# Gate product of an AdaLN feed-forward by Strassen's seven block products, with the down weights parked in DRAM

## The edit

The gate product takes two batches as a block matrix: two halves of the 512 inputs by two batches, against two halves of the inputs by pairs of 128-row blocks of the weights. Seven block products with summed operands replace eight; 24 steps `n` (pair of batches `i`, weight part `part`) of 84 matmuls stand in place of 48 chunks of 48. The summed weights are formed in the head by matmuls with signed identity blocks, in six rounds at batches 9 to 14, where three rounds of transposes stood at batches 9 to 11; ACT makes their high part, DVE the low part. The differences of the activations are formed on DVE (`combine`), their high parts on ACT (`upper_m`), their low parts on DVE (`lower_m`). Three of the products accumulate on a PSUM bank pair after ACT has copied what it held (`first_copy`, `u2_copy`, `u4_copy`), and DVE adds banks and copies into the four result quadrants while it takes the signed maximum (`sums`); the absolute maximum is one more pass (`largest`). The quantization of the 16 batches is split between DVE (4) and ACT (12). Finished down weights are not kept in SBUF during the gate stage: each slice is finished in a staging buffer, stored to `wdn_scr`, and loaded back at the start of the up stage. The loops of the gate stage are unrolled, and the adapter's down weights have two buffers instead of three. The up and down products are as before.

```diff
+NSG = B // 2 * NG
...
+    wdn_scr = nc.dram_tensor("wdn_scr", (2, P, NSL * SL), F16).ap()
...
+        z_bank, w_bank, x_bank, y_bank = [psum[:, 2 * n:2 * n + 2, :] for n in range(4)]
...
+        round_at = {9 + r: (r // 2, r % 2) for r in range(2 * NG)}
+
+        quant_dve, quant_act = (0, 2, 6, 14), (1, 3, 7, 15, 13, 5, 12, 4, 8, 9, 10, 11)
+        slice_at = {12: 0, 13: 1, 15: 2, 16: 3, 18: 4, 19: 5, 21: 6, 22: 7}
+        maxima_at = {4: (0, 1), 5: (2,), 6: (3,), 7: (4, 5)}
+        m_order = (1, 6, 2, 5, 7, 3, 4)
+        m_first = (1, 2, 6, 5, 7, 3, 4)
...
+                if s > 0:
+                    sp.wait_ge(prep_lo, NG + s)
+                if s > NSL:
+                    for n in range(2):
+                        sp.dma_start(wdn_scr[n][:, (s - 1 - NSL) * SL:(s - NSL) * SL], stage[n]).then_inc(wdn_out, 16)
+                    sp.wait_ge(wdn_out, 32 * (s - NSL))
...
+            def store_gate(n, u):
+                i, part = n // NG, n % NG
+                for done in ((c11_ok, c21_ok), (c12_ok, c22_ok))[u]:
+                    sp.wait_ge(done, 2 * n + 2)
+                sp.dma_start(gate_scr[(2 * i + u) * CPB + part].rearrange("p (g n) -> p g n", g=2),
+                             g_raw[n % 2][:, :, u, :]).then_inc(g_stored[n % 2], 16)
...
+            sp.wait_ge(wdn_out, 32 * NSL)
+            for n, w in enumerate((wu_hi, wu_lo)):
+                sp.dma_start(w[:, NSL:2 * NSL, :].rearrange("p a b -> p (a b)"), wdn_scr[n]).then_inc(wdn_in, 16)
...
+            def evac_round(p, kt):
+                act.wait_ge(part_tr, 2 * p + kt + 1)
+                hi = wgs[:, 2 * p + kt, 0:1792].rearrange("p (q c) -> p q c", q=2)
+                nc.scalar.activation(hi[:, :, 0:512], part_ps[0], ACT.Copy, scale=4.0)
+                nc.scalar.activation(hi[:, :, 512:896], part_ps[1], ACT.Copy).then_inc(part_hi_ok, 1)
...
+            def first_copy(n):
+
+                for g in range(2):
+                    act.wait_ge(p_done[1], 2 * n + g + 1)
+                    if g == 0 and n == 1:
+                        act.wait_ge(hq_ok, len(quant_dve))
+                        act.wait_ge(hqa_ok, 4)
+                    if g == 0 and n >= 2:
+                        act.wait_ge(g_stored[n % 2], 32 * (n // 2))
+                        act.wait_ge(g_abs, 4 * (n - 1))
+                    nc.scalar.activation(g_raw[n % 2][:, g, 0, 0:S], x_bank[:, g, :], ACT.Copy).then_inc(c1_ok, 1)
+
+            def u2_copy(n):
+                for g in range(2):
+                    act.wait_ge(p_done[6], 2 * n + g + 1)
+                    nc.scalar.activation(g_raw[n % 2][:, g, 0, S:2 * S], x_bank[:, g, :], ACT.Copy).then_inc(u2_ok, 1)
+
+            def u4_copy(n):
+                for g in range(2):
+                    act.wait_ge(p_done[5], 2 * n + g + 1)
+                    nc.scalar.activation(g_raw[n % 2][:, g, 1, 0:S], x_bank[:, g, :], ACT.Copy).then_inc(u4_ok, 1)
...
+            for n in range(NSG):
+                i, part = n // NG, n % NG
+                if n == 0:
+                    quant_h(1)
+                first_copy(n)
+                if n == 0:
+                    upper_m(0, 6)
+                    upper_m(0, 5)
+                    quant_h(3)
+                elif part == 0:
+                    upper_m(i, 7)
+                    upper_m(i, 3)
+                elif part == 2 and n < NSG - 1:
+                    upper_m(i + 1, 1)
+                elif part == 2:
+                    act.wait_ge(p_done[1], 2 * NSG)
+                    upper_h(0, 0)
+                u2_copy(n)
+                if n == 0:
+                    upper_m(0, 7)
+                if part == 2 and n < NSG - 1:
+                    upper_m(i + 1, 6)
+                if n == 1:
+                    quant_h(13)
+                    quant_h(5)
+                u4_copy(n)
+                if n == 0:
+                    upper_m(0, 3)
+                if part == 0:
+                    upper_m(i, 4)
+                if part == 2 and n < NSG - 1:
+                    upper_m(i + 1, 2)
+                    upper_m(i + 1, 5)
+                if n < 4:
+                    for j in ((7, 15), (12, 4), (8, 9), (10, 11))[n]:
+                        quant_h(j)
+                if n in slice_at:
+                    w_upper_u(slice_at[n])
+            act.wait_ge(p_done[7], 2 * NSG)
+            upper_h(1, 1)
...
+            def lower_round(p, kt):
+                dve.wait_ge(part_hi_ok, 2 * p + kt + 1)
+                hi, lo = [wgs[:, 2 * p + kt, n * 1792:(n + 1) * 1792].rearrange("p (q c) -> p q c", q=2) for n in range(2)]
+                V.scalar_tensor_tensor(lo[:, :, 0:512], part_ps[0], 4.0, hi[:, :, 0:512], ALU.mult, ALU.subtract)
+                V.scalar_tensor_tensor(lo[:, :, 512:896], part_ps[1], 1.0, hi[:, :, 512:896],
+                                       ALU.mult, ALU.subtract).then_inc(part_evac, 1)
...
+            def sums(n, product, copied, bank, at, copy_at, done, kind):
+
+                for g in range(2):
+                    dve.wait_ge(p_done[product], 2 * n + g + 1)
+                    dve.wait_ge(copied, 2 * n + g + 1)
+                    view = g_raw[n % 2][:, g, :, :].rearrange("p b n -> p (b n)")
+                    col_ = (2 * n + g) * 4 + kind
+                    V.tensor_tensor_reduce(view[:, at * S:(at + 1) * S], bank[:, g, :], view[:, copy_at * S:(copy_at + 1) * S],
+                                           1.0, 0.0, ALU.add, ALU.max, gpos[:, col_:col_ + 1]).then_inc(done, 1)
+
+            def c11(n):
+                sums(n, 2, c1_ok, z_bank, 0, 0, c11_ok, 0)
+
+            def c21(n):
+                sums(n, 4, u2_ok, y_bank, 1, 1, c21_ok, 1)
+
+            def c22(n):
+                sums(n, 7, u4_ok, y_bank, 3, 2, c22_ok, 2)
+
+            def c12(n):
+                dve.wait_ge(c22_ok, 2 * n + 2)
+                sums(n, 3, u4_ok, w_bank, 2, 2, c12_ok, 3)
+
+            def largest(n, u):
+
+                for done in ((c11_ok, c21_ok), (c12_ok, c22_ok))[u]:
+                    dve.wait_ge(done, 2 * n + 2)
+                for g in range(2):
+                    col_ = (2 * n + g) * 2 + u
+                    V.tensor_reduce(gabs[:, col_:col_ + 1], g_raw[n % 2][:, g, u, :], AX.X, ALU.max,
+                                    apply_absolute_value=True).then_inc(g_abs, 1)
...
+            def combine(i, n):
+
+                ta, tb = t_next if i else t_first
+                dst, a, b = {1: (ta, quadrant(i, 0, 1), quadrant(i, 0, 0)), 2: (tb, quadrant(i, 1, 1), ta),
...
+                V.tensor_tensor(dst, a, b, ALU.subtract).then_inc(t_ok, 1)
+
+            def lower_m(i, k_):
+
+                if k_ in (1, 2, 3):
+                    src = quadrant(i, *{1: (0, 0), 2: (1, 0), 3: (1, 1)}[k_])
+                    if i == 0 and k_ < 3:
+                        wait_hq(dve, 0)
+                        V.tensor_copy(m_hi[k_], src).then_inc(m_own, 1)
+                        dve.wait_ge(m_own, k_)
+                    else:
+                        dve.wait_ge(mh_ok, mh_count(i, k_))
+                    V.tensor_tensor(m_lo[k_], src, m_hi[k_], ALU.subtract).then_inc(m_ok, 1)
+                else:
+                    n = {5: 1, 6: 2, 7: 3, 4: 4}[k_]
+                    dve.wait_ge(mh_ok, mh_count(i, k_))
+                    dve.wait_ge(t_ok, t_count(i, n))
+                    src = (t_next if i else t_first)[(n - 1) % 2]
+                    V.scalar_tensor_tensor(m_lo[k_], src, 0.25, m_hi[k_], ALU.mult, ALU.subtract).then_inc(m_ok, 1)
...
+            for n in range(NSG):
+                i, part = n // NG, n % NG
+                if n == 0:
+                    quant_h(0)
+                    lower_m(0, 1)
+                    lower_m(0, 2)
+                    combine(0, 1)
+                    combine(0, 2)
+                    lower_m(0, 6)
+                    lower_m(0, 5)
+                    combine(0, 3)
+                    lower_m(0, 7)
+                    quant_h(2)
+                    combine(0, 4)
+                    lower_m(0, 3)
+                    quant_h(6)
+                else:
+                    c12(n - 1)
+                    largest(n - 1, 1)
+                    c21(n - 1)
+                    largest(n - 1, 0)
+                    if part == 0:
+                        lower_m(i, 7)
+                        lower_m(i, 3)
+                        combine(i, 4)
+                    if part == 1 and i + 1 < B // 2:
+                        combine(i + 1, 1)
+                        combine(i + 1, 2)
+                    if part == 2 and n < NSG - 1:
+                        lower_m(i + 1, 1)
+                        lower_m(i + 1, 6)
+                    if n == NSG - 1:
+                        dve.wait_ge(p_done[6], 2 * NSG)
+                        lower_h(0, 0)
+                c11(n)
+                if n in maxima_at:
+                    for q in maxima_at[n]:
+                        block_maxima(1, q // 3, q % 3)
+                if n == 8:
```

(195 more changed lines are left out.)

250 lines of the change are left out of this document (121 added, 129 removed).

## The computation

```python
# x: (16, 512, 512) f32; each batch picks one of 8 adapter profiles
z = relu(einsum('bsh,bhk->bsk', x, Wd) + bd)
y = x + einsum('bsk,bkh->bsh', z, Wu) + bu
h = layernorm(y) * g + b

def act_qdq(x):                 # one 16-bit scale for the whole tensor
    scale = max(max(abs(x)) / 32767, 1e-12)
    return clip(round(x / scale), -32768, 32767) * scale
# lpbq_dequant(w): 4-bit values, one scale for each 32 inputs
h = act_qdq(h)
up = act_qdq(h @ lpbq_dequant(w_up).T)        # w_up, w_gate: (1536, 512)
gate = act_qdq(h @ lpbq_dequant(w_gate).T)
sig = fixed_qdq_u16(sigmoid(gate))
gate = act_qdq(gate * sig)
o = act_qdq(gate * up)
out = x + o @ lpbq_dequant(w_down).T          # w_down: (512, 1536)
```

## Where the time went without the edit

| what | value |
|---|---|
| time, median of 3 runs | 1745.15 us (1744.25 to 1747.43) |
| time of the profiled execution | 1747.05 us |
| its span in the profile | 1745.2 us |
| PE busy | 1710.4 us (98% of the span), 7724 matmuls |
| DVE busy | 1132.4 us (65%) |
| ACT busy | 722.2 us (41%) |
| POOL busy | 70.5 us (4%) |
| mean granted TensorE clock | 0.995 of full speed |
| DMA | 358.08 MB, mean 205 GB/s |
| chain that ended last | PE 83%; DVE 6%; DMA 5%; issue 2%; ACT 2%; POOL 1% |

### One profiled run, no edit

The page is one execution under the profiler, slowest core; times in us unless marked ns, Lnnn a source line. Parts: engine busy times, 40 slices in busy tenths (PEclk is TensorE's granted clock), DMA queues, the critical chain, the costliest instruction groups (busy, mean ns, idle before and its releaser), DMA issues.

```text
span 1745.2 us, 19830 instructions
## 1 busy us (share of the span) xinstructions
PE 1710.4 (98%) x7724; PEld 776.5 (44%) x7724; DVE 1132.4 (65%) x965; ACT 722.2 (41%) x479; POOL 70.5 (4%) x45
## 2 busy tenths in 40 slices
PE   8899999999999999999999999999999999999999
PEld 3444444444444444444444444444444444444444
DVE  5796867866555644598888788888544345445543
ACT  2467511122222212488777787877302112112110
POOL 0052100001010000000000000000000000000000
PEclk9899999999999999999999999999999999999999
DMA  9565114556556222487777777778747556565652
GB/s 361 197 234 181 68 73 178 185 189 202 177 172 191 111 96 96 155 282 254 254 260 240 259 252 256 255 246 279 269 156 278 192 186 246 202 228 195 243 207 103
DMA packets 89206, 358.08 MB, mean 205 GB/s; under 512 B 10002, under 2 KB 10562, under 8 KB 63570
## 3 DMA queue, kind: packets, MB, share of 16 engines
q1 hardware_dynamic: 80674, 340.85, 55.7%
q10 hardware_dynamic: 8496, 16.78, 2.6%
HBM read 214.57 MB, written 143.02 MB: 205 GB/s over the span
## 4 chain that ended last, share of the span: by engine, by line
PE 83%; DVE 6%; DMA 5%; issue 2%; ACT 2%; POOL 1%; SPq 0%; POOLq 0%; DVEq 0%; ACTq 0%
PE psum L1202 19%; PE psum L1201 19%; PE psum L1203 19%; PE psum L1258 7%; PE psum L1260 7%; PE psum L1259 7%; DMA hmem<-up_scr 4%; PE psum L1139 3%; PE psum L1126 2%; PE psum L1147 1%; DVE arena L1062 1%; DVE hmem L1074 1%; ACT arena L664 1%; PE psum L1138 1%; DVE hmax L815 1%
## 5 line engine op out<-in xcount | busy, mean ns | idle before, releaser
L575 ACT ACTIVATE arena<-psum 128x2048 f32<-128x2048 f32 x95 | 178.1, 1875 | 412.2 <-PE psum L1203 412.2
L1201 PE MATMUL psum<-arena,wg_hi 128*128 128x512 f16 x768 | 291.4, 379 | 0.2 <-DVE arena L863 0.2
L1202 PE MATMUL psum<-arena,hmem 128*128 128x512 f16 x768 | 291.4, 379 | 0.0
L1203 PE MATMUL psum<-arena,hmem 128*128 128x512 f16 x768 | 291.4, 379 | 0.0
L1203 PE MATMUL psum<-arena,wg_lo 128*128 128x512 f16 x768 | 291.4, 379 | 0.0
L1202 PE MATMUL psum<-arena,wg_hi 128*128 128x512 f16 x768 | 291.4, 379 | 0.0
L1201 PE MATMUL psum<-arena,hmem 128*128 128x512 f16 x768 | 291.4, 379 | 0.0
L1258 PE MATMUL psum<-hmem 128*128 128x512 f16 x752 | 285.4, 380 | 4.4 <-DVE hmem L1067 4.4
L1260 PE MATMUL psum<-hmem 128*128 128x512 f16 x752 | 285.4, 380 | 0.0
L1259 PE MATMUL psum<-hmem 128*128 128x512 f16 x752 | 285.2, 379 | 0.0
L867 DVE TENSOR_REDUCE gmax<-arena 128x1 f32<-128x2048 f32 (+1 forms) x48 | 109.7, 2286 | 194.4 <-ACT arena L575 194.4
(11 more groups left out here) (155 smaller groups left out, 1841.2 us busy)
## 6 DMA issues: line engine op xcount, KB each, us to landing
gate_scr<-arena SPq DMA_DIRECT2D x48, 1024.0 KB, 3.9
hmem<-gate_scr SPq DMA_DIRECT2D x48, 1024.0 KB, 7.4
up_scr<-arena SPq DMA_DIRECT2D x47, 1024.0 KB, 4.8
hmem<-g_scr SPq DMA_DIRECT2D x48, 512.0 KB, 5.5
hmem<-up_scr SPq DMA_DIRECT2D x24, 1024.0 KB, 6.6
arena<-up_scr SPq DMA_DIRECT2D x24, 1024.0 KB, 8.8
hmem<-xT_in SPq DMA_DIRECT2D x16, 1024.0 KB, 5.5
arena<-x_in SPq DMA_DIRECT2D x16, 1024.0 KB, 7.0
```

The lines of the kernel that those rows point to most:

```text
L575: nc.scalar.activation(raw[m % 2], half1[m % 2], ACT.Copy).then_inc(done[m % 2], 1)
L1201: T.matmul(half[m % 2][:, o, :], hi, ah, start=(kt == 0), stop=False)
L1202: T.matmul(half[m % 2][:, o, :], hi, al, start=False, stop=False)
L1203: last = T.matmul(half[m % 2][:, o, :], lo, ah, start=False, stop=(kt == HK - 1))
```

## On the chip

The kernel needs nearly the same time, 0.22% more.

The changed kernel takes 1750.61 us (median of 13 runs, 1746.44 to 1755.34), the kernel before beside it 1746.37 us (13 runs). The ratio is 1.0022, with a 95% interval from 1.0012 to 1.0033: slower by about 4 us, where 1711 us was forecast. The profiled execution has a span of 1747.7 us against 1745.2 us, so 2.5 us of the difference can be read from the two traces.

What follows compares the result with a forecast made beforehand. TensorE was taken to bound the gate stage, and to lead the head. From 1745 us, 62 us saved, 17 us added in the head and 11 us of allowances gave 1711 us, range 1693 to 1736 us.

Steps and rivals of the forecast that it cites:

- 11 us for start, waits and down weights: Allowances added to the sum: 3 us slower start, 5 us waits in crowded steps, 3 us at the up stage's start.
- TensorE bounds the gate stage: Gate stage: about 2304 matmuls of 216 ns pass in 498 us; taking out 288 saves 62 us.
- DVE has 14 to 17.6 us of work in a step of 18.1 us: Gate stage: sums, maxima, splitting and a weight slice fit on DVE in a step of 84 matmuls.
- 5 us for waits in crowded steps: Gate stage: allowance for waits in steps where DVE gets close to full, 5 us in all.
- The strongest way to a slower kernel: Gate stage: fixed orders and full DVE cost TensorE 48 us instead of 5, about 1754 us; chance of slower 0.06.
- 17 us in the head for six rounds: Head: six rounds of 3.2 us, 19 us for 5.4 us, plus 0.5 us a round for DVE's low parts.
- 3 us for the slower start of the gate stage: Gate stage's start: an allowance of 3 us.
- 3 us at the start of the up stage for the down weights: Up stage's start: 3 MB of down weights come back in the gate chunks' queue, 3 us.

## Looking back

### Why the prediction was wrong

The forecast was 1711 us (1693 to 1736), made of 62 us saved, 17 us given back in the head, and 11 us for start, waits and down weights. Measured: 1750.6 us for 1746.4 us before.

**The main cause.** The seven-product scheme does remove 62 us of TensorE work, 288 matmuls of 216 ns, and all of it is given back, about two thirds of it in waits of TensorE and the low clock behind them. The largest part, 34.4 us, is lost between 460 and 720 us, where the slices of up and down weights are prepared: DVE stands still for 49.2 us in eight waits for slices that have not landed, and in its fixed order the adds and low parts that TensorE needs stand behind them. With the slices (and the last step of their scales) only moved to other places in the engines' orders, every instruction and byte kept, the kernel took 1725.4 us, 25.9 us less by the ratios. Another 9.9 us are lost in the head, because the adapter's down weights have two buffers for three and batch 2's load goes out last; with the third buffer and the early load back the kernel took 1741.7 us, with both edits 1717.6 us against 1747.5 us before. The other 18.9 us are the price of the six weight rounds in the head, which the forecast put at 17 us.

Point by point:

- *TensorE bounds the gate stage, 216 ns a matmul, 62 us less work.* Right. Where nothing waits, the new stage passes 918 matmuls in 198 us, 216 ns each.
- *DVE has 14 to 17.6 us of work in a step of 18.1 us, so it fits.* Right, and it was the wrong question. From 262 to 460 us DVE was busy for 172.6 of 198 us at TensorE's full rate, and in the run with the slices moved for 37.0 of 40 us. An add of 512 columns took 686 ns for the 684 used.
- *5 us for waits in crowded steps.* The step that failed: these waits cost 34.4 us. I added up work and did not ask when each slice's load is issued and lands. From its first issue to its landing a load took 14.3 us (528.98 to 543.24 us), and in both kernels all slices pass through one set of load buffers. Before the change the slices stood 31 us apart, SyncE issued each load 12 to 22 us before DVE's pass, and DVE waited for none (0 us in front of its first pass). In the changed kernel two things are wrong. The first slice of each pair has free load buffers, but its load stands in SyncE's order in the same step as DVE's pass, behind a store that waits for DVE's adds: the third slice's load went out 14.8 us after POOL had let the buffers go. That is 22.1 of the 49.2 us that DVE waited. The second slice is asked for 18 us after the first, and a turn of the buffers takes longer: 12.7 us of load, 3.5 of DVE, 1.5 of ACT, 3.7 of POOL and 4.5 of storing the finished down slice, 26.1 us in all, or 21.6 us where nothing is stored. That is the other 27.1 us.
- *The strongest way to a slower kernel: DVE so full that TensorE waits 2 us in each of 24 steps.* The fixed orders did make TensorE wait, but not because DVE was full, and that this rival's 1754 us lies near the measured 1750.6 us is luck. The steps without slices lost about 1 us (35.4 less 34.4). With the down slices not staged and slices 1 to 7 loading a third of their bytes, the same passes in the same places cost TensorE nothing after slice 0.
- *17 us in the head for six rounds, by TensorE's time and 0.5 us a round for the low parts.* The size was near, the path not. It was 18.9 us, which is the head's 28.8 us less the 9.9 us of the load order (77.41 to 87.29 us at the same step of POOL); the run with three buffers started its gate stage 18.8 us later than the kernel before. But TensorE's 3.43 us a round (forecast 3.2; 60 blocks of 56 ns make 3.4) are not on the chain of the changed kernel from 152 to 240 us. It runs through ACT's high parts (1.6 us), which were not in the sum, and DVE's low parts (2.1 us for the 0.5 allowed), so that the nearness is in part luck.
- *The third buffer.* It was not in the sum at all. The change takes it away and also moves batch 2's load to the end of the first burst, and the head's DMA engines were fully busy there (395 GB/s from 13 to 38 us before). Batch 0 had let its buffer go at 11.3 us, and the load went out at 19.55 us (8.90 us before the change), so the place in the order cost more of the delay than the missing buffer; the run that brought the buffer back moved the load as well, and the two were not tried apart. Together they cost 6.27 us of idle time and 3.27 us more (6.70 less 3.43) because TensorE then ran at 1.2 GHz. The Trainium skill, "TensorE: Matmul & The Clock Gate", section "What's actually happening", says that this clock follows how busy the array has been; the trace agrees, with 0.80 as the granted clock from 13 to 38 us where it was 1.00 before.
- *3 us for the slower start of the gate stage, 3 us at the start of the up stage for the down weights.* Too much: about 1 us, and 0.1 us (the up stage took 496.7 us against 496.6).

The sum by what was measured: 1745.2 - 62.2 + 9.9 + 18.9 + 34.4 + 1.0 + 0.5 = 1747.7 us, the changed kernel's span. (1.0 us is what else the gate stage lost, 0.5 the up stage and after. The split is read from one trace of each kernel.)

Still open: how the 34.4 us divide between the late issue of the loads, the nine-piece load and the staging through DRAM. The run that moved the slices changed issue times and distances together, and the run with a third of the load for slices 1 to 7 and no staging took both of these away at once.

### What to carry to other kernels

When a change shortens the stage that sets the time, what runs beside it keeps its own length: list every buffer ring, add up one full turn (load from first issue, each engine's pass, store) and compare it with the distance between two uses, not only the busy time with the step. Then look where the load stands in the order of the engine that issues it, and what it waits behind: free buffers do not help if it is issued in the same step in which it is needed. A wait at the head of an in-order engine blocks all that stands behind it, so put a pass whose input comes by DMA where it has surely landed, even if that looks late. And price a lost buffer: where DMA is saturated, a load that a smaller ring moves to the end of the queue arrives last.

### What the runs showed of the hardware that was not expected

- DVE ran at 92% busy (37.0 of 40 us), and TensorE, which waits on it several times in a step, kept its full rate of 187 matmuls in 40 us.
- An idle time of TensorE costs more than itself: after 6.27 us of waiting the next eight matmuls took 6.70 us instead of 3.43, so the gap cost 9.5 us. In the slice windows 8.7 of the 31.4 us lost were not idle time, in windows with a granted clock down to 0.91.
- With 3 MB of stores issued just before a nine-piece load, DVE waited 13.5 us for it, where the waits for such loads in the changed kernel were at most 9.2 us.
- Times of the kernel with the late slices scatter from 1746.4 to 1755.3 us (13 runs); with the slices moved, from 1724.3 to 1726.0 us (only 4 runs).
